# Gated network of a decoder layer: tiles of 128 hidden units instead of 112, a joint last tile, and a new order of the work around them

**Profile.** One profiled execution on the slowest core, in us unless ns is written; L12 is line 12 of the kernel. 1 busy time (PEld: TensorE's weight loads), 2 busy tenths in 40 slices (PEclk: granted clock), 3 DMA queues, 4 the chain that ended last, 5 costly groups with the idle time before them and its releaser, 6 DMA issues. The chain is left out here.

```text
span 2311.8 us, 39759 instructions
## 1 busy us (share of the span) xinstructions
PE 2036.8 (88%) x12992; PEld 1413.1 (61%) x13056; DVE 1556.2 (67%) x2761; ACT 1141.3 (49%) x2247; POOL 877.9 (38%) x1276
## 2 busy tenths in 40 slices
PE   6786958999999975899999999999999999977998
PEld 5665846877777863555566556655566555535554
DVE  6897434555565444777877788777787777734776
ACT  6774234333434322365555555555555555554554
POOL 4444624444545432233343333433334333341332
PEclk9998979999999988999999999999999999997999
DMA  3443021122211125444333443334332443211222
GB/s 110 143 144 128 0 73 37 65 72 73 73 64 54 46 74 116 82 89 112 85 78 76 98 106 81 74 89 98 99 88 67 96 98 81 41 59 46 88 76 73
DMA packets 104479, 187.90 MB, mean 81 GB/s; under 512 B 27800, under 2 KB 77848, under 8 KB 98184
## 3 DMA queue, kind: packets, MB, share of 16 engines
q1 hardware_dynamic: 104328, 185.97, 29.9%
HBM read 110.07 MB, written 58.79 MB: 73 GB/s over the span
## 5 line engine op out<-in xcount | busy, mean ns | idle before, releaser
L1683 DVE TENSOR_REDUCE at_mneg<-at_ps_s 128x1 f32<-128x384 f32 (+3 forms) x704 | 437.8, 635 | 114.0 <-PE at_ps_s L1324 93.8
L1455 ACT ACTIVATE at_pt<-at_ps_w 128x512 f32<-128x512 f32 x640 | 375.1, 596 | 241.6 <-PE at_ps_w L1335 241.1
L1538 POOL TENSOR_SCALAR_AFFINE_SELECT at_pt<-at_pt 128x256 f32<-128x256 f32 (+1 forms) x640 | 230.6, 365 | 591.1 <-ACT at_pt L1455 588.5
L1323 PE MATMUL at_ps_s<-at_ks,at_qs 96*128 96x128 bf16 (+3 forms) x1024 | 258.3, 305 | 44.8 <-DVE at_mneg L1683 30.2
L1335 PE MATMUL at_ps_w<-at_qs,at_ks 97*128 97x512 bf16 (+3 forms) x1024 | 243.6, 300 | 8.5 <-ACT at_pt L1455 4.4
L1323 PEld LDWEIGHTS at_ps_s<-at_ks,at_qs 96*128 96x128 bf16 x1024 | 87.1, 99 | 236.0 <-DVE at_mneg L1683 135.9
L856 POOL TENSOR_TENSOR ml_m_lo<-ml_m,ml_m_hi 112x512 fp32r<-112x512 f32 x96 | 132.2, 1379 | 251.3 <-ACT ml_m_hi L784 251.2
L803 ACT ACTIVATE ml_gl<-ml_ps_g 112x512 f32<-112x512 f32 x96 | 57.4, 598 | 275.3 <-PE ml_ps_u L125 275.2
L1351 PE MATMUL at_ps_o<-at_pt,at_val 128*32 128x512 f32 (+3 forms) x2048 | 167.7, 446 | 9.3 <-POOL at_pt L1538 9.2
L1324 PE MATMUL at_ps_s<-at_mask,at_ident 128*128 128x128 bf16 (+1 forms) x640 | 148.1, 231 | 0.0
L1494 POOL TENSOR_TENSOR at_parts<-at_rest,at_parts 128x512 bf16<-128x512 f32 x64 | 74.4, 1162 | 157.0 <-ACT at_parts L1436 157.0
(11 more groups left out here) (235 smaller groups left out, 5615.3 us busy)
## 6 DMA issues: line engine op xcount, KB each, us to landing
parts_d<-at_parts SPq DMA_DIRECT2D x64, 384.0 KB, 2.5
at_ks<-parts_d SPq DMA_DIRECT2D x192, 128.0 KB, 7.4
at_qs<-parts_d SPq DMA_DIRECT2D x32, 384.0 KB, 4.9
pj_xin<-in_x SPq DMA_DIRECT2D x16, 512.0 KB, 5.1
gate_d<-pj_zc SPq DMA_DIRECT2D x16, 512.0 KB, 2.6
xv_all<-pj_turned_xv SPq DMA_DIRECT2D x16, 512.0 KB, 4.1
ml_turned_y<-xv_all SPq DMA_DIRECT2D x16, 512.0 KB, 3.4
ml_x<-gate_d SPq DMA_DIRECT2D x16, 512.0 KB, 4.3
```

Source lines behind the costliest of these rows:

```text
L1323: pe.matmul(out[:, i, :], qs[par][0:ROWS, h, toks], ks[par][0:ROWS, h, 0:(qt + 1) * P], start=i == 0, stop=False)
L1455: act.activation(pt[u % RING][:], ps_w[u % 2][:], ACT.Exp, scale=SCALE).then_inc(exped, 1)
L1538: pool.affine_select(out=diag, in_=diag, compare_op=ALU.is_ge, fill=0.0, base=0, pattern=pattern, channel_multiplier=-1).then_inc(cut, 1)
L1683: dve.tensor_reduce(mneg[:, g, h0 % HG:h0 % HG + count, qt], view_score(ps_s[s % 2], qt, count), AX_X, ALU.max, negate=True).then_inc(maxe ...
```

**Starting point.**

| what | value |
| --- | --- |
| median of 3 runs | 2316.83 us (2316.38 to 2319.52) |
| profiled execution, its time | 2313.56 us |
| profiled execution, its span | 2311.8 us |
| PE busy | 2036.8 us (88%) |
| DVE busy | 1556.2 us (67%) |
| ACT busy | 1141.3 us (49%) |
| POOL busy | 877.9 us (38%) |
| 396.4 to 796.4 us, PE busy, granted clock | 371.10 us, 1.00 |

**Task.**

```python
y = (yconv + xv * D_skip[None, :, None]) * x2
y = y.transpose(0, 2, 1)
y = y @ out_proj_w.T + u
zm = rmsnorm(y, post_norm_w)
mlp = jax.nn.gelu(zm @ l1_w.T) * (zm @ l2_w.T) @ l3_w.T
return y + mlp
...
x = _layernorm(x + _L0_attn_ref(x, ...), axis=-1)
```

**Patch.** The hidden units are cut into five tiles of 128, and the remaining 32 of gate and 32 of up form one joint tile of 128 columns (64 of them zero). Its gate lies on rows 0 to 31 and its up on rows 32 to 63 of one PSUM buffer. The down product takes six tiles of 128 rows, the last with zeros behind row 32. On TensorE the transposes move from behind tile 3 to behind tile 2, on ScalarE and VectorE the splits from behind tile 4 to behind tile 3, on GpSimd the low half of the next gated input from behind tile 4 to behind tile 2 and the residual sum from behind tile 2 to behind tile 1. The scaling of the layernorm moves from VectorE to ScalarE, with a shift that GpSimd computes in two further small operations.

```diff
-FF, FT, FM = 672, 6, 112
+FF, FT = 672, 6
+FW = (FT - 1) * P
+FR = FF - FW
...
+        def rows(k):
+
+            return slice(0, P if k < FT - 1 else FR)
...
         @block.scalar
...
+            def layernorm(b):
+                act.wait_ge(lnr_set, 2 * b + 2)
+                for q in range(QT):
+                    act.activation(r[:, q, :], r[:, q, :], ACT.Identity, bias=shift[:, q:q + 1],
+                                   scale=lnr[:, q:q + 1]).then_inc(x1_set, 1)
...
-                    act.activation(gl[k % 2][:], ps_g[k % 2][0:FM, :], ACT.Gelu_apprx_tanh).then_inc(gelu_done, 1)
+                    act.activation(gl[k % 2][rows(k), :], ps_g[k % 2][rows(k), :], ACT.Gelu_apprx_tanh).then_inc(gelu_done, 1)
...
-                    if k == 4 and not is_last(b):
+                    if k == 3 and not is_last(b):
                         high(b + 1, 1 - par)
-                    if k == 4 and not (isinstance(b, int) and b + 2 >= B):
+                    if k == 3 and not (isinstance(b, int) and b + 2 >= B):
                         y2_split(b + 2)
                 product_high(b, par, FT - 1)
+                if not (isinstance(b, int) and b == 0):
+                    layernorm(b - 1)
             over(act, B, step)
+            layernorm(B - 1)
...
         @block.gpsimd
...
             def ln_root(b):
                 pool.wait_ge(aggr, QT * (b + 1))
+                wait(pool, lnr_set, 2 * b)
                 settle(pool, pool_settled)
                 pool.tensor_scalar(lnv[:], mv[:, :, 1], 1.0, LN_EPS, ALU.mult, ALU.add).then_inc(lnv_set, 1)
-                pool.wait_ge(lnv_set, b + 1)
+                pool.tensor_scalar(less[:], mv[:, :, 0], -1.0, 0.0, ALU.mult, ALU.add).then_inc(lnv_set, 1)
+                pool.wait_ge(lnv_set, 2 * b + 2)
                 wait(pool, x1_set, QT * b)
                 pool.tensor_tensor(lnr[:], lnv[:], mhalf[:], ALU.pow).then_inc(lnr_set, 1)
+                pool.wait_ge(lnr_set, 2 * b + 1)
+                pool.tensor_tensor(shift[:], less[:], lnr[:], ALU.mult).then_inc(lnr_set, 1)
...
-                    if k == 2 and not is_last(b):
+                    if k == 1 and not is_last(b):
                         residual(b + 1, 1 - par)
+                    if k == 2 and not (isinstance(b, int) and b + 2 >= B):
+                        y2_rest(b + 2)
                     if k == 3 and not (isinstance(b, int) and b == 0):
                         ln_root(b - 1)
-                    if k == 4 and not (isinstance(b, int) and b + 2 >= B):
-                        y2_rest(b + 2)
...
         @block.tensor
...
-                    cols = slice(k * FM, (k + 1) * FM)
                     right = [(t_hi[par][:, j, :], t_lo[par][:, j, :]) for j in range(KT)]
-                    products3(pe, ps_g[k % 2][0:FM, :], [(wg[0][:, j, cols], wg[1][:, j, cols]) for j in range(KT)], right)
-                    products3(pe, ps_u[k % 2][0:FM, :], [(wu[0][:, j, cols], wu[1][:, j, cols]) for j in range(KT)],
-                              right).then_inc(fed, 1)
+                    if k < FT - 1:
+                        cols = slice(k * P, (k + 1) * P)
+                        products3(pe, ps_g[k % 2][:], [(wg[0][:, j, cols], wg[1][:, j, cols]) for j in range(KT)], right)
+                        mm = products3(pe, ps_u[k % 2][:], [(wu[0][:, j, cols], wu[1][:, j, cols]) for j in range(KT)], right)
+                    else:
+                        mm = products3(pe, ps_g[k % 2][:], [(wt[0][:, j, :], wt[1][:, j, :]) for j in range(KT)], right)
+                    mm.then_inc(fed, 1)
...
-                    if k == 3 and not is_last(b):
+                    if k == 2 and not is_last(b):
                         turn(b + 1)
...
         @block.vector
...
-            def layernorm(b):
-                dve.wait_ge(lnr_set, b + 1)
-                for q in range(QT):
-                    dve.tensor_scalar(r[:, q, :], r[:, q, :], mv[:, q, 0:1], lnr[:, q:q + 1],
-                                      ALU.subtract, ALU.mult).then_inc(x1_set, 1)
-
...
-                    dve.tensor_tensor(m[k % 2][:], gl[k % 2][:], ps_u[k % 2][0:FM, :], ALU.mult).then_inc(prod_done, 1)
+                    up = ps_u[k % 2][:] if k < FT - 1 else ps_g[k % 2][FR:2 * FR, :]
+                    dve.tensor_tensor(m[k % 2][rows(k), :], gl[k % 2][rows(k), :], up, ALU.mult).then_inc(prod_done, 1)
...
-                    if k == 4 and not is_last(b):
+                    if k == 3 and not is_last(b):
                         low(b + 1, 1 - par)
-                if not (isinstance(b, int) and b == 0):
-                    layernorm(b - 1)
```

More of the change, by code:

```diff
@@ L158, in __init__ @@
             [n.sb(f"{name}{i}", shape, F32R, side="right") for i in range(2)]
-            for name, shape in (("wo", [P, KT, D]), ("wg", [P, KT, FF]), ("wu", [P, KT, FF]), ("wd", [FM, FT, D])))
+            for name, shape in (("wo", [P, KT, D]), ("wg", [P, KT, FW]), ("wu", [P, KT, FW]), ("wd", [P, FT, D])))
+        self.wt = [n.sb(f"wt{i}", [P, KT, P], F32R, side="right") for i in range(2)]
         self.par_loaded, self.w_high, self.w_low = (n.sem(s) for s in ("par_loaded", "w_high", "w_low"))
-        self.w_loaded = [n.sem(f"w_loaded{i}") for i in range(4)]
+        self.w_loaded = [n.sem(f"w_loaded{i}") for i in range(5)]
 class Early:
@@ L522, in _, with longconv @@
             over_late(dve, B, step)
-def longconv(nc, f, xv_all, gw, w_out, w_gate, w_up, w_down, w_scale, c_ident):
+def longconv(nc, f, xv_all, gw, w_out, w_gate, w_up, w_tail, w_down, w_scale, c_ident):
     NP = G // 2
@@ L536, in longconv @@
         state = [n.sb(f"state{i}", [P, W + 1]) for i in range(2)]
-        raws = [n.sb("raw_o", [P, KT, D]), n.sb("raw_g", [P, KT, FF]), n.sb("raw_u", [P, KT, FF]), n.sb("raw_d", [FM, FT, D])]
+        raws = [n.sb("raw_o", [P, KT, D]), n.sb("raw_g", [P, KT, FW]), n.sb("raw_u", [P, KT, FW]), n.sb("raw_t", [P, KT, P]),
+                n.sb("raw_d", [P, FT, D])]
         ps_u = [n.psum(f"ps_u{i}", [P, 512]) for i in range(2)]
@@ L552, in over_pairs @@
                 step(p, p % R)
-        WEIGHTS = {NP - 4: (0, 1), NP - 3: (2,), NP - 2: (3,)}
-        weights = (gw.wo, gw.wg, gw.wu, gw.wd)
+        WEIGHTS = {NP - 4: (0, 1), NP - 3: (2, 3), NP - 2: (4,)}
+        weights = (gw.wo, gw.wg, gw.wu, gw.wt, gw.wd)
         @block.sync
         def _(sp):
-            for k, w in enumerate((w_out, w_gate, w_up, w_down)):
+            for k, w in enumerate((w_out, w_gate, w_up, w_tail, w_down)):
                 sp.dma_start(raws[k][:], w).then_inc(gw.w_loaded[k], 16)
@@ L568, in weight_high @@
                 hi = weights[k][0]
-                if k in (1, 2):
+                if k in (1, 2, 3):
                     act.wait_ge(gw.par_loaded, 32)
@@ L638, in weight_low @@
                 hi, lo = weights[k]
-                dve.wait_ge(gw.w_high, (1, 3, 5, 6)[k])
-                if k in (1, 2):
+                dve.wait_ge(gw.w_high, (1, 3, 5, 7, 8)[k])
+                if k in (1, 2, 3):
                     for j in range(KT):
@@ L668, in mlp @@
         n = Names(nc, ctx, "ml")
-        ident, wo, wg, wu, wd = gw.ident, gw.wo, gw.wg, gw.wu, gw.wd
+        ident, wo, wg, wu, wt, wd = gw.ident, gw.wo, gw.wg, gw.wu, gw.wt, gw.wd
         x2 = n.sb("x2", [P, KT, T])
@@ L680, in mlp @@
         t_lo = [n.sb(f"t_lo{i}", [P, KT, T], F32R) for i in range(2)]
[L681 to L684, removed]
+        gl = [n.sb(f"gl{i}", [P, T]) for i in range(2)]
+        m = [n.sb(f"m{i}", [P, T]) for i in range(2)]
+        m_hi = [n.sb(f"m_hi{i}", [P, T], F32R) for i in range(FT + 2)]
+        m_lo = [n.sb(f"m_lo{i}", [P, T], F32R) for i in range(FT + 2)]
         r = n.sb("r", [P, QT, D])
-        ss, ms, rstd, mhalf, lnv, lnr = (n.sb(s, [P, QT]) for s in ("ss", "ms", "rstd", "mhalf", "lnv", "lnr"))
+        ss, ms, rstd, mhalf, lnv, lnr, less, shift = (
+            n.sb(s, [P, QT]) for s in ("ss", "ms", "rstd", "mhalf", "lnv", "lnr", "less", "shift"))
         bn, mv = n.sb("bn", [P, QT, 6]), n.sb("mv", [P, QT, 2])
@@ L701, in mlp @@
             n.sem(s) for s in ("r_set", "stats", "aggr", "lnv_set", "lnr_set", "x1_set"))
+        cleared = n.sem("cleared")
         pool_settled, dve_settled = n.sem("pool_settled"), n.sem("dve_settled")
@@ L783, in product_high @@
                     wait(act, down_ready, b - 1)
-                act.activation(m_hi[slot(k, par)][:], m[k % 2][:], ACT.Copy).then_inc(m_high, 1)
+                act.activation(m_hi[slot(k, par)][rows(k), :], m[k % 2][rows(k), :], ACT.Copy).then_inc(m_high, 1)
             def norm(b):
@@ L855, in step @@
                     pool.wait_ge(m_high, FT * b + k + 1)
-                    pool.tensor_tensor(m_lo[slot(k, par)][:], m[k % 2][:], m_hi[slot(k, par)][:].bitcast(F32),
-                                       ALU.subtract).then_inc(m_low, 1)
+                    pool.tensor_tensor(m_lo[slot(k, par)][rows(k), :], m[k % 2][rows(k), :],
```

(30 more changed lines are left out.)

**Forecast.** The prediction took TensorE to bound the gated stage: 22.5 us of matmuls plus 28.9 us of waits, less 7.5 us given back, make 44 us saved. It forecast 2273 us, between 2264 and 2288.

**After the run.** The kernel now needs 1.8% less time.

The kernel after the change took 2276.36 us (median of 4 runs, 2275.67 to 2277.47) against 2316.89 us before, measured side by side: 40.5 us less, ratio 0.9822, 95% interval 0.9807 to 0.9838. The profiled execution took 2277.47 us, its span is 2275.8 us.

What follows compares the result with a forecast made beforehand.

Steps and rivals of the forecast that it cites:

- set the pace: Gated stage: TensorE is the limit, so matmuls removed there and its two waits count in full.
- The matmuls: TensorE, gate and up: six of 72 matmuls per batch go, 96 at about 0.235 us, 22.5 us.
- The old waits: TensorE's waits for low halves of gated input (20.0 us) and transposed rows (8.9 us) both go: 28.9 us.
- The new waits: Next batch's first tile, for the fifth tile's product, some 0.25 us; about as much before the down product; 7 us over 14 batches.
- the split of the gated input may delay the fifth tile's gelu: ScalarE: the input split may delay this gelu, within the new wait of some 0.25 us at the next batch's first tile.
- The chain in front of the down product: Layernorm on ScalarE delays the next gelu and with it VectorE's residual sum: about 0.25 us before the down product.
- The wider tiles: TensorE: tiles of 128 columns instead of 112 should cost no more, since the moved length stays 512.
- The layernorm: Its leaving VectorE, which was not the limit, brings nothing alone.
- The other engines have slack: Gated stage: engines other than TensorE have slack; no size given.
- The end of the stage: Two small GpSimd operations join the chain at the end of the gated stage: 0.5 us more.
- The strongest way to end slower: ScalarE's layernorm, waiting for GpSimd's root, holds the next gelu; residual sum 4 us late in 15 batches: 60 us, about 2326 us.

**Why the prediction came close, and which steps missed.**

The change made the kernel 40.5 us faster (2316.89 to 2276.36 us); the forecast was 44 us, 2273 us with a range of 2264 to 2288.

**Main cause.** TensorE, which is busy for 93% of this stage before and 98% after, no longer waits for GpSimd's low half of the next gated input and for VectorE's low half of the transposed rows. Before, these two waits cost 1.77 and 0.82 us of each batch, from the start of one matmul to the start of the next. With the new order and the layernorm's move, but the old six tiles of 112, the kernel took 2285.39 us, 32 us faster than before. Both moves are needed: with GpSimd's old order put back into the changed kernel (residual sum behind the third tile, low half of the gated input behind the fifth) it took 2345.83 us, with the transposes and the splits of their rows put back 2304.91 us, against 2276.36 us with both. TensorE did not set the pace alone, as the prediction had it; a chain that ends on GpSimd set the period with it: from the end of the fourth tile to the next out product, which needs its low half, 11.8 us passed in the kernel before, as much with the new tiles alone, and 11.9 us with the old GpSimd order put back, however much TensorE had to do in between.

**The matmuls: right in number, wrong in what they are worth.** The prediction counted six matmuls of 512 columns per batch, 22.5 us, "in full". They did go: the last tile is 1.40 us of matmuls instead of 2.8. But with the new tiles alone, in the old order, the kernel gained only 4.8 us (2317.77 to 2312.96 us), because the transposed rows come a fixed time after the fifth tile and the shorter last tile only lengthened the wait for them, from 0.7 to 2.1 us, and because GpSimd's low half would have held TensorE one tile later all the same. On top of the new order the tiles are worth 9 us (2285.39 to 2276.36 us). The terms of the sum depend on each other; added up as separate gains they come near the total only because the change makes both moves at once, and because two further errors cancel.

**The old waits: both gone, and sized too low.** 28.9 us was taken from the idle times of 13 batches in the listing of the waits. From start to start the two cost 2.59 us per batch, 36 us over 14 batches: 7 us more than was counted. The reason given, that each low half comes about a tile sooner against waits of at most 1.53 us, held.

**The new waits: the term that was mis-sized.** The prediction put "some 0.25 us" on the wait for the fifth tile's product "and about as much before the down product", 7 us in all. They are 0.33 us and 0.57 us, and a third, about 0.3 us in front of the last tile, was not foreseen: there the last tile needs the product of the fourth tile, which VectorE makes late, since its gating multiply takes 2.65 us beside GpSimd's residual sum; where that sum came behind the multiply (GpSimd's old order put back), the multiply took 1.23 us and this wait was gone. Together the new waits are about 1.2 us per batch, 17 us over 14, which is 10 us more than was counted. This error and the one on the old waits have opposite signs and nearly cancel; that the total came so close is partly luck. That the split of the gated input may delay the fifth tile's gelu was foreseen, and it did. The chain in front of the down product was named in part: it begins earlier than the layernorm, at GpSimd, where the low half of the fourth tile now stands behind that of the gated input, so that the last product starts after 2.6 us of waiting.

**The wider tiles: nearly free, as forecast.** A full tile takes 2.80 us with 128 columns and 2.76 to 2.78 us with 112, some 2 us over the whole stage; the down product takes 8.48 us with either number of rows where nothing precedes it that waits.

**The layernorm: right that it brings nothing by itself.** With its scaling put back on VectorE the changed kernel took 2276.36 us, the same. So VectorE's residual sum isn't late because ScalarE does the scaling, as the prediction had it: in the mean of nine batches 5.19 us pass from the last product to that sum with the layernorm on ScalarE, 5.31 us with it on VectorE.

**"The other engines have slack": wrong for GpSimd.** It is busy for 38% of the span in the kernel before, yet there 10.3 us of its work, nearly without a pause, led up to the low half that TensorE needed. With its old order put back into the changed kernel it was 10.5 us, and that kernel was 28 us slower than the one before: TensorE's way to the start of that chain was longer by the transposes, now ahead of the fourth tile (0.79 us), and by an out product that took 4.46 us at a lowered clock instead of 2.89.

**The end of the stage: sized too low.** 0.5 us was forecast for the layernorm's two GpSimd operations. Against the changed kernel with the scaling on VectorE, TensorE's wait for the last low half is 6.6 us instead of 5.8, and its gap before the attention 8.2 us instead of 6.9: 2.1 us. The two kernels take the same time nevertheless, and why these 2.1 us don't show in it stays open; the runs of the second lie 2.6 us apart.

**The strongest way to end slower** did not come: it was a residual sum 4 us late in every batch, behind ScalarE's layernorm. It holds the down product by 0.6 us.

**What to carry to other kernels.**

Where one engine is paced by chains of others, a saving on it is worth only what the chains let through: with the tiles alone 1.4 us of matmuls per batch went straight into a longer wait. Shorten the chain first, or both together, and forecast such a change as one schedule, with each engine's program order, not as a sum of terms. A busy share says little on this: GpSimd, at 38% of the span, held up the kernel before, since its order put 8 us of other work in front of the one result that TensorE needed.

**What the runs showed of the hardware that was not expected.**

**VectorE and GpSimd in each other's way.** In the kernel before, the gating multiply of two SBUF tiles takes 1.23 us and starts ahead of GpSimd's operation, which then takes longer (VectorE and GpSimd in the timeline of all engines before):

```profile
771.16 1.23 DVE L937 TENSOR_TENSOR ml_y<-ml_y,ml_x 128x1024 f32<-128x1024 f32 x1
771.80 1.74 POOL L856 TENSOR_TENSOR ml_m_lo<-ml_m,ml_m_hi 112x512 fp32r<-112x512 f32 x1 [1.47 <-ACT ml_m_hi L784]
```

After the change the same multiply starts at 736.22 us, while GpSimd's residual sum runs until 737.79, and takes 2.65 us; the low half that GpSimd starts at 737.80 takes 2.23 us instead of 1.29. Each ends as if it had begun when the other was done: 737.79 + 1.23 = 739.02 against 738.87, and 738.87 + 1.29 = 740.16 against 740.03. With GpSimd's old order put back into the changed kernel, the residual sum came behind the multiply, and the multiply took 1.23 us. The products, with one input in PSUM, take 0.67 us beside GpSimd and 0.69 us without. The Trainium skill, page "SBUF — State Buffer", section "Who interferes with whom", states that a VectorE instruction with two SBUF inputs contends with a GpSimd instruction that reads SBUF. These rows agree: 2.65 us instead of 1.23 for the multiply.

**A wait can cost more than itself.** With GpSimd's old order put back into the changed kernel, TensorE waited 4.4 us per batch; behind that wait the granted clock of the out product was 0.62, and it took 4.46 instead of 2.83 us. With the transposes put back it waited 2.1 us for the transposed rows, and the clock fell in the tile behind them in 4 of 14 batches (4.44 instead of 2.90 us for a tile). With the new tiles in the old order, after waits of the same length, it fell in 8 of 14 and cost nothing, as TensorE had to wait for GpSimd behind that tile anyway. With the waits of at most 1.5 us in the kernel before, the granted clock was 1.00 over 400 us.

**The scaling of the layernorm** takes 0.59 us per 128x256 on ScalarE, with scale and bias per row, against 0.41 us in the median on VectorE in the kernel before, where a set of four beside GpSimd took as much as 5.65 us.
